# Top-1 routing and row scatter moved into the attention stage, one batch at a time

**Profiler page.** The page is one execution under the profiler, slowest core; times in us unless marked ns, Lnnn a source line. Parts: engine busy times, 40 slices in busy tenths (PEclk is TensorE's granted clock), DMA queues, the critical chain, the costliest instruction groups (busy, mean ns, idle before and its releaser), DMA issues. The chain is left out here.

```text
span 1854.4 us, 27967 instructions
## 1 busy us (share of the span) xinstructions
PE 1525.2 (82%) x9790; PEld 1090.1 (59%) x9790; DVE 899.7 (49%) x2481; ACT 753.9 (41%) x2206; POOL 620.3 (33%) x635
## 2 busy tenths in 40 slices
PE   5787835997377676479999989998799999999996
PEld 4555525997365555335555555555666677776664
DVE  3556541221379999237777777777313121111332
ACT  3445411221157777426666666666421111111110
POOL 1333331000567777114444444444413200003400
PEclk8888767999579998579999999899799999999998
DMA  6222117996200000167777776666560115531100
GB/s 192 86 79 84 38 39 272 338 345 211 61 8 14 16 11 9 48 195 211 202 205 201 201 202 195 193 191 184 187 181 24 36 52 161 157 114 33 33 15 20
DMA packets 180087, 233.89 MB, mean 126 GB/s; under 512 B 25805, under 2 KB 167224, under 8 KB 179442
## 3 DMA queue, kind: packets, MB, share of 16 engines
q1 hardware_dynamic: 170994, 221.83, 39.8%
q0 software_dynamic: 8960, 10.35, 2.0%
HBM read 169.03 MB, written 66.09 MB: 127 GB/s over the span
## 5 line engine op out<-in xcount | busy, mean ns | idle before, releaser
L1487 POOL TENSOR_TENSOR f_sc<-f_sc,f_mask 112x1500 f32<-112x1500 f32 x64 | 199.2, 3112 | 294.6 <-DVE f_sc L1762 294.6
L1671 ACT ACTIVATE f_sc<-f_sc,f_nmax 112x375 f32<-112x375 f32 x256 | 153.8, 604 | 7.0 <-DVE f_nmax L1770 7.0
L1578 PEld LDWEIGHTS ps<-f_ident,f_sc 112*125 112x125 f32 x768 | 96.5, 193 | 82.5 <-issue 64.5
L2257 DVE TENSOR_TENSOR g_h<-ps,g_sil 128x448 f32<-128x448 f32 x64 | 40.0, 624 | 205.9 <-ACT g_sil L2130 205.9
L2130 ACT ACTIVATE g_sil<-ps 128x448 f32<-128x448 f32 x64 | 34.8, 544 | 249.1 <-PE ps L2025 249.1
L1578 PE MATMUL ps<-f_ident,f_sc 112*125 112x112 f32 x768 | 119.3, 293 | 14.1 <-ACT f_sc L1671 7.3
L1762 DVE TENSOR_TENSOR f_sc<-ps,f_rel_in 112x750 f32<-112x750 f32 x128 | 115.4, 932 | 28.6 <-PE ps L1523 28.2
L1664 ACT ACTIVATE f_pt<-ps 125x448 f32<-125x448 f32 x192 | 96.3, 534 | 70.6 <-PE ps L1578 70.3
L1770 DVE CUSTOM_DVE_ANT_0 f_sc<-f_sc,ps 112x375 f32<-112x375 f32 x256 | 122.8, 536 | 0.0
L2025 PE MATMUL ps<-xt,sg 128*128 128x448 f32 x256 | 108.5, 547 | 0.9 <-ACT g_yd L2146 0.6
L2025 PE MATMUL ps<-xt,su 128*128 128x448 f32 x256 | 107.8, 544 | 0.0
(11 more groups left out here) (369 smaller groups left out, 3236.2 us busy)
## 6 DMA issues: line engine op xcount, KB each, us to landing
c_w<-in_L_ffn_W SPq DMA_DIRECT2D x42, 1024.0 KB, 6.1
rel<-f_rel_out SPq DMA_DIRECT2D x64, 658.0 KB, 4.3
f_rel_in<-rel SPq DMA_DIRECT2D x64, 656.2 KB, 5.9
g_rg<-in_L_ffn_rg SPq DMA_DIRECT2D x8, 1024.0 KB, 11.4
g_ru<-in_L_ffn_ru SPq DMA_DIRECT2D x8, 1024.0 KB, 12.6
g_rd<-in_L_ffn_rd SPq DMA_DIRECT2D x8, 1024.0 KB, 10.8
b_ct<-in_ctx_T SPq DMA_DIRECT2D x16, 375.0 KB, 4.0
b_cr<-in_ctx SPq DMA_DIRECT2D x16, 375.0 KB
```

Of the source, the lines that this page charges most:

```text
L1487: nc.gpsimd.tensor_tensor(part, part, mask[:, n % 2, :].unsqueeze(1).broadcast_to([S, 4, C]), ALU.mult).then_inc(s["mul"], 1)
L1578: mm = nc.tensor.transpose(ps[0:CP, t, r * S:(r + 1) * S], sc[:, 4 * g + r, c * CP:(c + 1) * CP], ident[:, :])
L1671: op = nc.scalar.activation(sc[:, h, :], sc[:, h, :], ACT.Exp, bias=nmax[:, h:h + 1], scale=-1.0, accum_out=rsum[:, b % 2, head:head + 1])
```

**Starting point.**

| what | value |
|---|---|
| median of 3 runs | 1864.02 us |
| the profiled execution's own time | 1856.1 us |
| its span | 1854.4 us |
| PE busy, whole span | 1525.2 us (82%) |
| DVE busy, whole span | 899.7 us (49%) |
| attention stage, 80 to 120 us: PE, DVE, ACT, POOL busy | 31.86, 24.40, 19.59, 14.90 of 40 us; DMA share 0.28 |
| handoff, 240 to 280 us: PE busy | 12.52 of 40 us, granted clock 0.54 |
| DVE L560 `b_h` (h2), mean of one | 484 ns |
| DVE L486 `b_xo` (x2), mean of one | 751 ns |
| DVE L493 `b_cmax` (context maximum), mean of one | 548 ns |
| DVE L565 `lg` (112x8), mean of one | 156 ns |
| PE L374 (route) and L358 (project_out), first to last of a step | 0.47 and 1.12 us |
| clear of `xs`: one DMA, size, time to landing | 2688 KB, 16.6 us |
| highest DMA rate in a slice of the first 310 us up to 50 us (the slice in which the clear runs) | 345 GB/s |
| scatter of one batch, POOL L687 | 947 ns, landing 5.8 us |

**Task.**

```python
# 1: attention over the 8 most similar earlier tokens, then blend, gelu
sim = einsum('btd,bsd->bts', x, x) / sqrt(D)
A = top-8 of the strictly lower triangle of sim, as 0/1
score = where(A, (x Wq)(x Wk)^T / sqrt(32), -1e9)
msg = softmax(score) @ x
x = layernorm(x + gelu((mix * x + (1 - mix) * msg) * gain + bias) * scale)
# 2: cross attention
probs = softmax((x Wq + bq)(ctx Wk)^T / sqrt(D))
x = layernorm(x + (probs @ (ctx Wv + bv)) Wo + bo)
# 3: top-1 experts
router_probs = softmax(x @ Wr + br)
gates, idx = max(router_probs), argmax(router_probs)
xn = normalise(x) * ln_g + ln_b
h = relu(xn @ W1[idx] + b1[idx])
x = layernorm(x + (h @ W2[idx] + b2[idx]) * gates)
# 4-6: relation attention, relative attention, top-2 and shared experts
```

**Change tried.**

`xs` gets a fixed area of T = 1792 rows for each expert (14336 rows, plus 1024 to read past the end) instead of 21 packed tiles, so the slot of a token depends only on earlier tokens. The pipeline gets one more batch, v = n-1: VectorE finds the chosen expert after the logits (in step t), TensorE adds the rank within the batch and a running count, which starts at expert number times 1792 (through `ohsum`, 16 a row over 112 rows), and GpSimd scatters that batch's rows. The clear is done in four parts of 32 DMAs in all plus one. The order inside a step is changed: the message product comes first on TensorE, the context scores after the similarity, and the sum, norm and x2 of the context attention move from step r to step t on VectorE. ScalarE's order follows: Gelu first, the copy of `pc` after that of `xt`. `top1_experts` keeps the count of tiles, computes for each tile the row at which it begins, and loads rows from there; its outputs stay packed, and the packed slots that the later gather reads are computed after the tile table.

```diff
+                def clear(g):
+
+                    rows = B // ZG * S
+                    area = xs[0:E * T, :].rearrange("(e g n p) d -> g p e n d", e=E, g=ZG, p=rows // CLEARED)[g]
+                    for e in range(E):
+                        sp.dma_start(area[:, e, :, :], zero[0:rows // CLEARED, :].unsqueeze(1).broadcast_to([rows // CLEARED, CLEARED, D])).then_inc(zeroed[g], 16)
+
                 sp.wait_ge(s["zero"], 1)
-                sp.dma_start(xs.rearrange("(n p) d -> p n d", p=MT), zero[:, :].unsqueeze(1).broadcast_to([MT, NT, D])).then_inc(s["zeroed"], 16)
+                clear(0)
...
+                    if 1 <= n + 3 < ZG:
+                        clear(n + 3)
+                    if n + 3 == ZG:
+                        sp.dma_start(xs[E * T:E * T + E * MT, :].rearrange("(n p) d -> p n d", p=MT), zero[:, :].unsqueeze(1).broadcast_to([MT, E, D])).then_inc(zeroed[ZG], 16)
...
+                sp.wait_ge(s["scattered"], 16 * B)
...
+                def scatter(b):
+
+                    if b % (B // ZG) == 0:
+                        pool.wait_ge(zeroed[b // (B // ZG)], 16 * E)
+                    pool.wait_ge(s["slot"], b + 1)
+                    pool.wait_ge(s["n3"], b + 1)
+                    pool.indirect_dma_start(xs[:, :], bass.IndirectOffsetOnAxis(ap=slot[:, b:b + 1], axis=0), xrow[:, b, :], None).then_inc(s["scattered"], 16)
...
+                    if live(v) and v < B - 1:
+                        scatter(v)
...
+                def place(b):
+
+                    pe.wait_ge(s["oh"], b + 1)
+                    if b:
+                        pe.wait_ge(s["ohsum"], b)
+                    else:
+                        pe.wait_ge(s["before"], 1)
+                        pe.wait_ge(s["ohsum0"], 1)
+                    nc.tensor.matmul(ps[0:S, ROUTE, 320:320 + E], before[:, :], oh[:, b, :], start=True, stop=False)
+                    nc.tensor.matmul(ps[0:S, ROUTE, 320:320 + E], ones[0:S, 0:S], ohsum[:, :], start=False, stop=True).then_inc(s["place"], 1)
...
-                for n in range(-3, B):
-                    p, q, r, t = n + 3, n + 2, n + 1, n
-                    if live(r):
-                        context_scores(r)
+                for n in range(-3, B + 1):
+                    p, q, r, t, v = n + 3, n + 2, n + 1, n, n - 1
                     if live(q):
                         message(q)
                     if live(p):
                         similarity(p)
+                    if live(r):
+                        context_scores(r)
+                    if live(p):
+                        score(p)
+                    if live(v):
+                        place(v)
                     if live(t):
                         turn_routed(t)
-                    if live(r):
-                        turn_context(r)
-                    if live(p):
-                        score(p)
                     if p == 0:
                         combined_weights()
                     if live(r):
+                        turn_context(r)
+                    if live(q):
+                        turn_rows(q)
+                    if live(r):
                         context_values(r)
+                    if live(p):
+                        turn_adjacent(p)
+                    if live(q):
+                        query(q)
                     if live(t):
                         route(t)
                     if live(r):
                         project_out(r)
-                    if live(q):
-                        turn_rows(q)
-                    if live(p):
-                        turn_adjacent(p)
-                    if live(q):
-                        query(q)
...
-                for n in range(-3, B):
-                    p, q, r, t = n + 3, n + 2, n + 1, n
-                    i, j, k, l = p % 2, q % 2, r % 2, t % 2
-                    if live(r):
-                        dve.wait_ge(s["cscore"], r + 1)
-                        nc.vector.tensor_reduce(cmax[:, k:k + 1], ps[0:S, CTX, 0:C], AX_X, ALU.max, negate=True).then_inc(s["cmax"], 1)
+                dve.wait_ge(s["rank"], 1)
+                dve.wait_ge(s["ohsum0"], 1)
+                for n in range(-3, B + 1):
+                    p, q, r, t, v = n + 3, n + 2, n + 1, n, n - 1
+                    i, j, k, l, o = p % 2, q % 2, r % 2, t % 2, v % 2
                     if live(q):
                         dve.wait_ge(s["rmix"], q + 1)
                         dve.wait_ge(s["msg"], q + 1)
@@ -498,39 +549,58 @@
                         dve.wait_ge(s["bl1"], q + 1)
                         dve.wait_ge(s["xg"], q + 1)
                         nc.vector.tensor_tensor(bl[:, j, :], bl1[:, j, :], xg[:, q % U, :], ALU.add).then_inc(s["bl"], 1)
+                    if live(t):
+                        dve.wait_ge(s["rinv"], t + 1)
+                        dve.wait_ge(s["o"], t + 1)
+                        dve.wait_ge(s["xbias"], t + 1)
+                        nc.vector.scalar_tensor_tensor(h2[:, l, :], ps[0:S, PC, 256:512], rinv[:, l:l + 1], xbias[:, t % U, :], ALU.mult, ALU.add).then_inc(s["h2"], 1)
                     if live(p):
                         dve.wait_ge(s["sim"], p + 1)
                         nc.vector.tensor_tensor(sim[:, i, :], ps[0:S, SIM, 0:S], causal[:, :], ALU.add).then_inc(s["masked"], 1)
+                    if live(v):
+                        dve.wait_ge(s["first"], v + 1)
+                        nc.vector.tensor_scalar(oh[:, v, :], eqr[:, o, :], first[:, o:o + 1], None, ALU.is_equal).then_inc(s["oh"], 1)
+                    if live(t):
+                        dve.wait_ge(s["h2"], t + 1)
+                        moments("ln", t + 1, h2[:, l, :], stats[:, l, :], agg[:, t % U, :])
+                    if live(p):
                         dve.wait_ge(s["masked"], p + 1)
                         nc.vector.max(top[:, i, :], sim[:, i, :]).then_inc(s["top"], 1)
-                    if live(t):
-                        dve.wait_ge(s["x2"], t + 1)
-                        nc.vector.bn_stats(stats2[:, l, :], xo[:, t % U, :]).then_inc(s["ff_stats"], 1)
-                    if live(p):
                         dve.wait_ge(s["top"], p + 1)
                         nc.vector.match_replace(rep[:, i, :], top[:, i, :], sim[:, i, :], 3.0e38).then_inc(s["rep"], 1)
+                    if live(q):
+                        dve.wait_ge(s["gelu"], q + 1)
+                        nc.vector.scalar_tensor_tensor(res[:, j, :], dlt[:, j, :], mix[:, 7:8], xa[:, q % U, :], ALU.mult, ALU.add).then_inc(s["res"], 1)
                     if live(t):
-                        dve.wait_ge(s["ff_stats"], t + 1)
-                        nc.vector.bn_aggr(agg2[:, t % U, 0:2], stats2[:, l, :]).then_inc(s["ff_aggr"], 1)
+                        if t >= U:
+                            dve.wait_ge(stored[t % U], 16 * (t // U))
+                        normalised("ln", t + 1, h2[:, l, :], agg[:, t % U, :], xo[:, t % U, :], "x2")
+                    if live(q):
+                        dve.wait_ge(s["res"], q + 1)
+                        moments("a", q + 1, res[:, j, :], stats0[:, j, :], agg0[:, q % U, :])
+                    if live(r):
+                        dve.wait_ge(s["cscore"], r + 1)
+                        nc.vector.tensor_reduce(cmax[:, k:k + 1], ps[0:S, CTX, 0:C], AX_X, ALU.max, negate=True).then_inc(s["cmax"], 1)
+                    if live(v):
+                        dve.wait_ge(s["place"], v + 1)
+                        dve.wait_ge(s["oh"], v + 1)
+                        nc.vector.tensor_tensor(pos[:, o, :], ps[0:S, ROUTE, 320:320 + E], oh[:, v, :], ALU.mult).then_inc(s["pos"], 1)
+                        nc.vector.tensor_tensor(ohsum[:, :], ohsum[:, :], oh[:, v, :], ALU.add).then_inc(s["ohsum"], 1)
+                        dve.wait_ge(s["pos"], v + 1)
+                        nc.vector.tensor_reduce(slotf[:, v:v + 1], pos[:, o, :], AX_X, ALU.add).then_inc(s["slotf"], 1)
                     if live(p):
                         dve.wait_ge(s["rep"], p + 1)
                         nc.vector.tensor_tensor(new[:, i, :], rep[:, i, :], sim[:, i, :], ALU.not_equal).then_inc(s["new"], 1)
-                    if live(t):
-                        dve.wait_ge(s["ff_aggr"], t + 1)
-                        nc.vector.tensor_scalar(agg2[:, t % U, 2:3], agg2[:, t % U, 1:2], LN_EPS, None, ALU.add).then_inc(s["ff_vare"], 1)
+                    if live(v):
+                        dve.wait_ge(s["slotf"], v + 1)
+                        nc.vector.tensor_copy(slot[:, v:v + 1], slotf[:, v:v + 1]).then_inc(s["slot"], 1)
+                    if live(q):
+                        normalised("a", q + 1, res[:, j, :], agg0[:, q % U, :], x1[:, q % U, :], "x1")
                     if live(p):
                         dve.wait_ge(s["new"], p + 1)
                         nc.vector.scalar_tensor_tensor(adj[:, i, :], sim[:, i, :], 0.1 * NEG, new[:, i, :], ALU.is_gt, ALU.mult).then_inc(s["adj"], 1)
-                    if live(q):
```

(135 more changed lines are left out.)

98 lines of the change are left out of this document (36 added, 62 removed).

**Predicted.** The prediction took a TensorE and VectorE cycle to bound attention steps, and a full TensorE, with DMA at its rate, the expert stage. It summed 1864 - 20 + 3 + 3 = 1850 us, rounded down to 1849, range 1831 to 1866.

**Effect.** Faster: a run takes 1.4% less time than it did.

The changed kernel takes 1829.55 us (median of 4 runs, 1826.85 to 1839.06) against 1860.89 us before (median of 4 runs on the same chip, the three known ones among them). The ratio is 0.9859, 95% interval [0.9833, 0.9886], so 21 to 31 us faster. The forecast was 1849 us. The two profiled spans are 1854.4 and 1829.9 us, 24.5 us apart; where the time went is read from them.

A forecast was written before the change was run, and what follows sets the result against it.

The forecast's parts named there:

- a path of about 21.5 us: Last logits to first expert matmul: first up-projection near 278.5 instead of 299, by less serial scatter and a shorter table chain.
- the term for the attention stage: Attention stage: 0 for 16 steps, give or take 8, plus 3 us because the larger clear delays loads.
- 3 us of stalls: Attention stage: the clear grows from 2.7 to 15.7 MB, about 38 us more queue time, costing 3 us.
- 0 for 16 steps: Attention steps: the new order and the added routing together change the time by 0, give or take 8 us.
- unchanged within 0.5 us: One steady attention step: work taken out and work put in leave its length the same within 0.5 us.
- a balance: Attention step: 2 us of scores and 1.7 us of Gelu wait out, about 3 us VectorE and 1.5 us in.
- the handoff: From the last logits to the first expert up-projection: this stretch gets 20 us shorter.
- the row loads standing behind two tiles of weights: Before the first expert tile: row loads queue behind weights; after the change rows and first weights land together, within the 20 us.
- The 3 us that the prediction gave back in the expert stage: Expert stage: paced by a full TensorE with DMA at its rate; less prefetched at the start costs 3 us.

**Why the prediction was wrong: what it said and what the runs showed.**

**The main cause of the gain.** The kernel is faster because the path from the last router logits to the first expert matmul fell from 42.05 to 20.49 us. Sixteen scatters used to be issued there one after another; now one is. When they alone were put back behind the attention stage, that path grew by 17.1 us and the kernel took 1846.01 us, 17 us more than the changed one by the ratios to the kernel before. The prediction said this, with a path of about 21.5 us. This step held, to 1 us.

**The step that failed: the term for the attention stage.** The prediction put this stage at 3 us of stalls and its new order at nothing ("0 for 16 steps"), so that the last logits came 3 us later. They came 2.7 us earlier, an error of 5.7 us, and the zero is where it lies. With the new order alone and the old routing the last logits came 5.7 us earlier than in the kernel before and the kernel took 1849.7 us, some 5 us less, since the steps that fill the pipeline fell from 14.87 and 14.59 us to 10.52 and 10.54; the prediction looked at one steady step and never at the filling ones. Against the kernel with the new order alone, all that the change adds to the stage (clears, routing and scatters) costs 3.0 us, as much as the prediction allowed for stalls.

**Where the 3 us stand.** In the changed kernel two early steps took 15.42 and 16.99 us, with waits of 3.64 and 4.94 us for token rows that were issued behind 8 clears. With the clears spread over more steps the two were 11.48 and 12.76 us and the last logits came 4.9 us earlier than in the changed kernel. With the clears left in bulk and the scatters taken out of the steps they were 12.76 and 14.26 us and the last logits came 2.6 us earlier than in it. So clears and scatters together made the stall, not the clears alone, which the prediction named. Each figure is from one trace, and the last logits of two kernels with the same attention stage stood 1.2 us apart.

**The steady step: the forecast held, its working did not.** The prediction called the step unchanged within 0.5 us; it was 13.58 us and is 13.71. But it took 12.66 us for it, from a timeline cut at the edge of its window, which showed three of the four context products. And it got to "unchanged" as a balance: 2 us of context scores and a wait of 1.7 us for Gelu taken out, about 3 us of VectorE work and 1.5 us of TensorE work put in. The traces don't show these sizes. The stretch from the message product to the adjacency maximum, where the 3 us were to go, grew by 0.45 us (7.44 to 7.89), and the one from the maximum to the next message product grew by 0.2 (5.65 to 5.87) though the scores had left it: the context values (2.90 us) and the query product (1.91 us) stand in it now, both at half the clock. With the new order and no routing at all the step was 13.66 us already. That the sum came out near zero was in good part luck.

**What the prediction did not see: the order is what pays for the routing.** With the routing merged and the old order kept, the handoff was short (20.37 us), yet the steady step was 15.28 us and the kernel took 1861.93 us, 0.39% slower than before. Putting the scatter elsewhere in GpSimd's step did not help (15.27 us, 0.31% slower). So routing adds 1.7 us to a step in the old order and 0.05 in the new one. Order alone gives about 5 us, routing alone costs about 7, and both together give 26 by the ratios: the two halves of the change can't be judged one at a time.

**Rows and weights.** The prediction named the row loads standing behind two tiles of weights as part of the handoff. That was wrong as a cause of time: with the rows put ahead of the weights in the kernel before, the first up-projection came 4.0 us sooner after the logits, 3.0 of them were lost to the next weights, and the kernel took 1857.56 us, ratio 1.0003. The rows waited for the last scatter. The 3 us that the prediction gave back in the expert stage were 2.5 in the trace, with one wait of 3.2 us for weights.

**The rest of the miss.** The forecast terms add up to -14 us (-20, +3, +3), and the spans of the two traces are 24.5 us apart. Of the 10.5 us between, 5.7 lie in the attention stage, 1.5 in the handoff (21.5 for the 20), 0.5 in the expert stage and 2.8 in later sublayers that nobody changed. The medians lie 31.3 us apart; by the ratio and its interval the gain is 26 us, 21 to 31. The forecast also started from 1864 us, where four runs of the kernel before have their median at 1860.89. The same stretch of unchanged code differed by up to 6.0 us between eight traces, so the last few us of the total have no cause that these runs show. The fastest end of the range, 1831 us, was 1.5 us above the measured 1829.55.

**What to carry to other kernels.**

Work that is serial between two stages is worth its full length when it is moved into a loop with room, and worth nothing if the loop's cycle pays for it: before moving it, follow the cycle of one step and see that no old operation on it has to wait behind a new one. When a change has two halves, measure each alone and both together: here each alone gave -5 and +7 us, and both -26. Read the steps that fill a pipeline as well as the steady one, and take a period from two instances of the same operation, not from the edge of a window.

**What the runs showed of the hardware.**

With the new order TensorE's granted clock fell in the steady stage. The same 40 us in the kernel before and after (windows: PE, PEld, DVE, ACT, POOL busy, granted clock, DMA share, GB/s):

```profile
120.00:160.00 40.00, 31.87 (x168) 23.18 (x167) 23.85 (x93) 19.59 (x45) 14.92 (x24) 0.84 0.29 81
```

```profile
120.00:160.00 40.00, 34.67 (x177) 28.94 (x177) 26.39 (x112) 18.62 (x45) 17.93 (x26) 0.74 0.33 95
```

With the new order and no routing it was 0.75. The clock has two levels here, 2.4 GHz (1.00) and 1.2 GHz (0.50), and the mean says how the stretch is shared between them. The context values took 1.59 us in a step of the kernel before, at a granted clock of 1.00, right after a run of products with hardly a gap:

```profile
125.13 1.59 PE L351 MATMUL ps<-b_pt,b_cr 125*128 125x112 f32 x12 [0.17 <-ACT b_pt L425]
...
130.54 1.15 PE L321 MATMUL ps<-b_xt,b_wqk 128*128 128x112 f32 x8 [0.35 <-ACT b_xt L447]
```

In a step of the kernel after they took 2.90 us at a clock of 0.50:

```profile
121.95 0.61 PE L417 MATMUL ps<-b_ident,b_xo 112*128 112x112 f32 x2 [1.61 <-DVE b_pos L587]
...
123.99 2.90 PE L390 MATMUL ps<-b_pt,b_cr 125*128 125x112 f32 x12 [0.17 <-ACT b_pt L483]
...
126.87 1.91 PE L360 MATMUL ps<-b_xt,b_wqk 128*128 128x112 f32 x8
```

There TensorE had stood idle for 1.61 us before the transposes at 121.95, and the clock was 0.50 from those on; the query product that followed went from 1.15 us at 1.00 to 1.91 us at 0.51. In exchange the context scores fell from 2.79 us at 0.51 to 1.52 us at 1.00. The values and the query are 2.1 us more. By the rows they stand between the adjacency maximum and the next message product now, and the scores no longer do. The Trainium skill, "TensorE: Matmul & The Clock Gate", section "What's actually happening", says that the gate sets the clock by how busy TensorE has lately been; the busy time alone, 31.87 before and 34.67 us after, does not rank the two stretches, as slower products are themselves counted as busy.

The steady step hardly answered to the work in it. With the new order it was 13.66 us without any routing (VectorE busy 23.71 of 40 us between 120 and 160 us) and 13.71 us with it (26.39 of 40). An explanation that fits these numbers is that part of the cycle waits for TensorE's products at the lower clock; no run here held the clock, so it stays open.
